# Transposing the second half of x between the low-rank products of v and o, with staggered 4-bit passes

### What does this kernel compute?

```python
x = x + _layernorm(_L0_attn_ref(_layernorm(x), ...))
# inside _L0_attn_ref, x is the normed input
w = NF4[codes].reshape(O, I // 64, 64) * scales[:, :, None]
def _lin_lora(x, W, A, B):
    return x @ W.T + (x @ A.T) @ B.T
attn = (q + k + v) / 3.0              # three _lin_lora of x
x1 = x + o                            # o: _lin_lora of attn
g, u = ...                            # two _lin_lora of x1, 1792 wide
d = ...                               # _lin_lora of silu(g) * u
return x1 + d
```

### What does the change do?

Only the opening of the first layer changes. The six passes of units 2 to 7 are laid out by a list, `early_lines`, instead of pair by pair. Of x, only the first four tiles are transposed ahead of the m products through the ring `main`; the other four go as two pairs through the ring `lora`, the first pair behind the low-rank products of units 4 and 5, the second between `first_half` and `second_half`. Their split (`x_high`, `x_low`) follows behind `w_high(4)`. The low-rank factors are split after nine lines instead of twelve (`lora_high`), and `lora_low` comes ahead of the first `scaled`. `w_high(4)` comes after 35 lines instead of 39, `w_high(5)` after 41 instead of 42. From quarter step 14 on VectorE's program is the old one, apart from the last two tiles of x.

```diff
--- before.py
+++ after.py
@@ -292,12 +292,12 @@
             return [psum[:, i, :] if each == 1 else psum[:, i:i + each, :] for i in range(first, first + count * each, each)]
 
         j_hf = [(j, hf) for hf in range(HF) for j in range(KC)]
-        main = [("T", tt) for tt in range(TT)] + [("m", *t) for t in j_hf] + [("o", *t) for t in j_hf]
+        main = [("T", tt) for tt in range(4)] + [("m", *t) for t in j_hf] + [("o", *t) for t in j_hf]
         for oc in range(OC):
             for hf in range(HF):
                 main += [("g", oc, hf), ("u", oc, hf)]
         ring_main = Ring(S, "main", banks(0, 4), main)
-        ring_lora = Ring(S, "lora", banks(4, 2, 2), range(4, N_HU))
+        ring_lora = Ring(S, "lora", banks(4, 2, 2), [4, 5, ("T", 4), ("T", 6)] + list(range(6, N_HU)))
 
         ring_d = Ring(S, "down", banks(0, 2), range(TT))
         ring_b = Ring(S, "mix", banks(2, 3), range(TT))
@@ -425,10 +425,18 @@
             first_lines += [(i, 1), (i + 2, 0)]
         first_lines += [(NCH - 2, 1), (NCH - 1, 1)]
 
+        EARLY_Q = 14
+        early_lines = [(0, 2), (0, 3), (1, 2), (1, 3), (2, 2), (2, 3), (3, 2), (3, 3), (4, 2), (0, 4), (4, 3), (1, 4),
+                       (5, 2), (2, 4), (5, 3), (3, 4), (0, 5), (4, 4), (1, 5), (5, 4), (2, 5), (0, 6), (3, 5), (1, 6),
+                       (4, 5), (2, 6), (5, 5), (3, 6), (0, 7), (4, 6), (1, 7), (5, 6), (2, 7), (3, 7), (4, 7), (5, 7)]
+        assert sorted(early_lines) == [(i, n) for i in range(NCH) for n in range(2, 8)]
+
         def line_count(i, n):
 
             if n < 2:
                 return first_lines.index((i, n)) + 1
+            if n < 8:
+                return len(first_lines) + early_lines.index((i, n)) + 1
 
             first = n - n % 2
             return NCH * first + i * len(duo(n // 2)) + n % 2 + 1
@@ -682,6 +690,13 @@
                     ring_main.wait_full(act, ("u", 1, HF - 1))
                 high(hu_weight(n, 0), WB[n % 8].rearrange("p (k o) -> p k o", k=2), 1.0, S("w_high"))
 
+            def x_high(tt):
+
+                pair = ("T", tt - tt % 2)
+                ring_lora.wait_full(act, pair)
+                high(XT[0][:, :, P * tt:P * tt + P], ring_lora.at(pair)[:, tt % 2, :].rearrange("p (k t) -> p k t", k=KC), 1.0,
+                     S("At_high"))
+
             def x_deviation(tt):
 
                 act.wait_ge(S("Ax_stat"), 2 * tt + 2)
@@ -693,24 +708,36 @@
             act.wait_ge(S("table"), 1)
             for qq in range(4 * STEPS_A):
                 p, q = qq // 4, qq % 4
-                chain = [(i, n) for i in range(NCH) for n in duo(p)] if p else first_lines
-                for i, n in chain[q * len(chain) // 4:(q + 1) * len(chain) // 4]:
+                if p == 0:
+                    lines = first_lines[3 * q:3 * q + 3]
+                elif p < 4:
+                    lines = early_lines[3 * qq - 12:3 * qq - 9]
+                else:
+                    chain = [(i, n) for i in range(NCH) for n in duo(p)]
+                    lines = chain[q * len(chain) // 4:(q + 1) * len(chain) // 4]
+                if qq == 8:
+                    for tt in range(4, 8):
+                        x_deviation(tt)
+                for at_line, (i, n) in enumerate(lines):
+                    if at_line == 2 and qq == 11:
+                        w_high(4)
+                    if at_line == 2 and qq == 13:
+                        w_high(5)
                     line(i, n)
-                if qq == 12:
-                    w_high(4)
-                if qq == 13:
-                    w_high(5)
                 if q == 1 and p > 3:
                     for n in duo(p - 1):
                         w_high(n)
+                if qq == 2:
+                    lora_high()
                 if qq == 3:
-                    lora_high()
-                for half in range(2):
-                    for tt in range(4 * half, 4 * half + 4):
-                        if qq == 3 + half:
-                            x_deviation(tt)
-                        if qq == 6 + 4 * half:
-                            t_high("A", tt, ring_main, ("T", tt))
+                    for tt in range(4):
+                        x_deviation(tt)
+                if qq == 6:
+                    for tt in range(4):
+                        t_high("A", tt, ring_main, ("T", tt))
+                if qq in (12, 14):
+                    for tt in range(qq - 8, qq - 6):
+                        x_high(tt)
                 for _, j, hf in inner_at.get(qq, []):
                     ring_main.wait_read(act, ("u", j, hf))
                     high(H16[0][:, j, 512 * hf:512 * hf + 512], HFULL[:, (j * HF + hf) % 4, :], 1.0, S("h_high"))
@@ -986,41 +1013,59 @@
                 ring_lora.wait_full(dve, n)
                 V.tensor_tensor(v, ring_lora.at(n), v, ALU.add).then_inc(ring_lora.free(n), 1)
 
-            for n in duo(0):
+            def x_low(tt):
+
+                pair = ("T", tt - tt % 2)
+                cols_ = slice(P * tt, P * tt + P)
+                dve.wait_ge(S("At_high"), tt + 1)
+                low(XT[1][:, :, cols_], ring_lora.at(pair)[:, tt % 2, :].rearrange("p (k t) -> p k t", k=KC), 1.0,
+                    XT[0][:, :, cols_], ring_lora.free(pair) if tt % 2 else S("Ax_low"))
+
+            for n in range(4):
                 warp(n)
-            for qq in range(4 * STEPS_A):
+            for tt in range(4):
+                x_moments(tt)
+            warp(4)
+            lora_low()
+            scaled(0)
+            scaled(1)
+            for tt in range(4):
+                x_norm(tt)
+            for tt in range(4, 8):
+                x_moments(tt)
+            warp(5)
+            for tt in range(4):
+                t_low("A", tt, ring_main, ("T", tt))
+            scaled(2)
+            for tt in range(4, 8):
+                x_norm(tt)
+            scaled(3)
+            warp(6)
+            scaled(4)
+            add_lora(4)
+            w_low(4)
+            warp(7)
+            for tt in (4, 5):
+                x_low(tt)
+            scaled(5)
+            add_lora(5)
+            w_low(5)
+            warp(8)
+            for qq in range(EARLY_Q, 4 * STEPS_A):
                 p, q = qq // 4, qq % 4
-                if q == 0 and p != 1:
+                if q == 0:
                     for n in duo(p - 1):
                         scaled(n)
-                        if n == 5:
-                            w_low(4)
-                        if n >= 4:
-                            add_lora(n)
-                if qq == 3:
-                    warp(4)
-                    for n in duo(0):
-                        scaled(n)
-                if q in (1, 2) and qq != 5:
+                        add_lora(n)
+                if q in (1, 2):
                     for n in duo(p + 1)[q - 1:q]:
                         warp(n)
-                if qq == 13:
-                    w_low(5)
                 if q == 1 and p > 3:
                     for n in duo(p - 1):
                         w_low(n)
-                if qq == 4:
-                    lora_low()
-                for half in range(2):
-                    for tt in range(4 * half, 4 * half + 4):
-                        if qq == 2 + half:
-                            x_moments(tt)
-                        if qq == 4 + 2 * half:
-                            x_norm(tt)
-                for half in range(2):
-                    for tt in range(4 * half, 4 * half + 4):
-                        if qq == 6 + 4 * half:
-                            t_low("A", tt, ring_main, ("T", tt))
+                if qq == 14:
+                    for tt in (6, 7):
+                        x_low(tt)
                 for _, j, hf in inner_at.get(qq, []):
                     i = j * HF + hf
                     dve.wait_ge(S("h_high"), i + 1)
@@ -1392,35 +1437,50 @@
                     ins = mm(ring_main.at(("m", j, 0)), l, r, start=False, stop=(i == 5))
                 ins.then_inc(ring_main.full(("m", j, 0)), 1)
 
-            for qq in range(4 * STEPS_A):
+            def x_pair(tt):
+
+                pair = ("T", tt)
+                ring_lora.wait_free(pe, pair)
+                for i in range(2):
+                    pe.wait_ge(S("Axn"), tt + i + 1)
+                    for k in range(KC):
+                        ins = nc.tensor.transpose(ring_lora.at(pair)[:, i, P * k:P * k + P],
+                                                  XN_A[:, (tt + i) % 4, P * k:P * k + P], IDF)
+                ins.then_inc(ring_lora.full(pair), 1)
+
+            for tt in range(4):
+                pe.wait_ge(S("Axn"), tt + 1)
+                transposes(ring_main, ("T", tt), XN_A[:, tt, :])
+            qk_sum(4, 0)
+            qk_sum(5, 1)
+            for n in (4, 5):
+                qk_sum(n, n - 2)
+                lora(n)
+            x_pair(4)
+            for qq in range(EARLY_Q - 1, 4 * STEPS_A):
                 p, q = qq // 4, qq % 4
-                if qq in (5, 9):
```

(18 more changed lines are left out.)

### Where does the old version spend its time?

The page is one execution under the profiler, slowest core; times in us unless marked ns, Lnnn a source line. Parts: engine busy times, 40 slices in busy tenths (PEclk is TensorE's granted clock), DMA queues, the critical chain, the costliest instruction groups (busy, mean ns, idle before and its releaser), DMA issues.

```text
span 818.6 us, 10552 instructions
## 1 busy us (share of the span) xinstructions
PE 736.6 (90%) x4046; PEld 346.8 (42%) x4046; DVE 610.6 (75%) x1072; ACT 415.8 (51%) x572; POOL 5.6 (1%) x18
## 2 busy tenths in 40 slices
PE   0559999999999799999779899999898999999996
PEld 0324444444444355554545335333234444444442
DVE  7987989999973666654688677667958686666766
ACT  7998999999983411111101444545661332232322
POOL 0100000000000000000000000000000000000000
PEclk9979999999999899999869999999998999999998
DMA  9952212312514202008022902000440000000000
GB/s 331 256 145 73 80 65 77 104 52 72 142 44 159 102 2 28 1 17 140 4 27 58 206 2 104 2 2 1 155 155 1 1 14 14 1 13 14 14 14 26
DMA packets 22937, 55.59 MB, mean 68 GB/s; under 512 B 4312, under 2 KB 11800, under 8 KB 20616
## 3 DMA queue, kind: packets, MB, share of 16 engines
q1 hardware_dynamic: 22312, 51.89, 21.8%
q0 software_dynamic: 576, 3.03, 1.5%
HBM read 49.38 MB, written 5.54 MB: 67 GB/s over the span
## 4 chain that ended last, share of the span: by engine, by line
PE 70%; DVE 15%; ACT 8%; DMA 3%; issue 3%; SPq 1%; DVEq 0%; ACTq 0%
PE psum L1342 39%; PE psum L1551 7%; ACT arena L662 6%; PE psum L1510 4%; PE psum L1633 4%; DVE arena L1119 3%; DVE arena L910 3%; PE psum L1474 3%; PE psum L1593 3%; PE psum L1618 2%; ACT arena L648 2%; PE psum L1333 2%; PE psum L1511 1%; DVE arena L1183 1%; PE psum L1620 1%
## 5 line engine op out<-in xcount | busy, mean ns | idle before, releaser
L1342 PE MATMUL psum<-arena 128*128 128x512 f16 (+3 forms) x1984 | 385.7, 352 | 2.6 <-DVE arena L910 1.5
L1342 PEld LDWEIGHTS psum<-arena 128*128 128x128 f16 x1984 | 178.3, 98 | 204.7 <-issue 6.7
L662 ACT ACTIVATE arena<-arena 128x1024 f32<-128x1024 f32 x174 | 171.1, 1059 | 5.2 <-DVE arena L928 5.1
L1119 DVE TENSOR_REDUCE arena<-psum 128x1 f32<-128x512 f32 (+3 forms) x176 | 107.7, 638 | 41.6 <-PE psum L1511 40.0
L825 ACT ACTIVATE arena<-psum 128x1024 f32<-128x1024 f32 x80 | 80.5, 1023 | 73.4 <-PE psum L1620 36.9
L648 ACT ACTIVATE arena<-psum 128x512 f16<-128x512 f32 (+1 forms) x74 | 39.8, 568 | 138.0 <-PE psum L1333 63.1
L910 DVE SCALAR_TENSOR_TENSOR arena<-psum,arena 128x512 f16<-128x512 f32 (+1 forms) x74 | 45.9, 642 | 69.0 <-ACT arena L648 68.9
L1510 PE MATMUL psum<-arena 80*128 80x128 f16 (+3 forms) x256 | 72.2, 322 | 10.0 <-DVE arena L1119 7.9
L859 ACT ACTIVATE arena<-arena 128x512 f32<-128x512 f32 x64 | 45.4, 720 | 60.5 <-DVE arena L1266 60.4
L1551 PE MATMUL psum<-arena 128*128 128x512 f16 (+1 forms) x370 | 75.6, 356 | 0.0
L1333 PE MATMUL psum<-arena 128*128 128x128 f32 x160 | 26.0, 308 | 42.9 <-DVE arena L970 29.8
(11 more groups left out here) (103 smaller groups left out, 661.9 us busy)
## 6 DMA issues: line engine op xcount, KB each, us to landing
arena<-in_w_e SPq DMA_DIRECT2D x8, 1024.0 KB, 4.9
arena<-in_codes_gu SPq DMA_DIRECT2D x14, 512.0 KB, 4.2
arena<-in_codes_attn SPq DMA_DIRECT2D x8, 512.0 KB, 11.0
arena<-in_x SPq DMA_DIRECT2D x4, 1024.0 KB, 8.7
arena<-q_half SPq DMA_DIRECT2D x32, 128.0 KB, 4.7
arena<-in_codes_down SPq DMA_DIRECT2D x7, 512.0 KB, 5.0
arena<-in_scales_down SPq DMA_DIRECT2D x14, 256.0 KB
q_half<-arena SPq DMA_DIRECT2D x16, 128.0 KB, 1.9
```

The lines of the kernel that those rows point to most:

```text
L662: nc.scalar.activation(WB[n % 8], WB[n % 8], ACT.Prelu, bias=bias, scale=scale, alpha=slope).then_inc(S("line"), 1)
L1119: V.tensor_reduce(MX[:, tt, h:h + g], ring.at(key)[:, 0:g * w].rearrange("p (g w) -> p g w", g=g), AX_X, ALU.max).then_inc(ring.free(key), 1)
L1342: ins = mm(dst, l, r, start=(i == 0), stop=(i == len(pairs) - 1))
```

### How long did it take before?

| | |
|---|---|
| time, median of 3 runs | 820.67 us (818.62 to 821.53) |
| time of the profiled execution | 820.43 us |
| span of the profile | 818.6 us |
| TensorE busy | 736.6 us (90%) |
| VectorE busy | 610.6 us (75%) |
| ScalarE busy | 415.8 us (51%) |

### What was expected?

ScalarE was taken to bound the first 55 us, TensorE the rest. 5.9 us moved ahead, less about 1 us transposes, 1 to 2 us VectorE, 1 us unit 7, left about 3 us: 817.7 from 820.67 us, range 814.5 to 821.0.

### Did it help?

The kernel needs nearly the same time, 0.35% more.

The changed kernel takes 823.27 us (median of 16 runs, 818.97 to 827.06), the kernel before, measured beside it, 820.62 us (817.66 to 822.77). The ratio is 1.0035 with a 95% interval of 1.002 to 1.005: slower by 2.65 us by the medians, by about 2.9 us by the ratio. The profiled execution of the changed kernel took 822.48 us, its span is 820.7 us.

What follows compares the result with a forecast made beforehand.

Steps and rivals of the forecast that it cites:

- 5.9 us of work from in front of v's split: ScalarE's queue ahead of v's first split: four passes and four splits of x leave, 4 x 0.97 + 2.05 = 5.9 us.
- 1 us to eight transposes: TensorE, between the halves of the m products: eight transposes cost about 1 us, at most double at half clock.
- 1 to 2 us to VectorE: VectorE has to keep pace in the opening; its staggered queue probably gives 1 to 2 us back.
- 1 us to the low-rank product of unit 7: Later in the opening, unit 7's low-rank product waits for the split of the last x tile, put at another 1 us.
- ScalarE's 3.41 us ahead of the first m result: ScalarE's idle time before the first m result should vanish; its 3.41 us was said to agree with the gain of about 3 us.
- without a gap up to v's split: In the first 55 us ScalarE is the limit, running gapless up to the split of v's first unit at 53.12 us.
- TensorE stayed full behind the opening: From the m products on TensorE stays full, one hole at 110 to 120 us, so bringing them forward should keep its gain.
- The strongest way to the other side: Low-rank factors or x's second half late, TensorE waits between halves and at unit 7: 823 us; slower by over 0.3%, chance 0.13.

Runs made afterwards that it cites:

- the second measurement: The changed kernel, unaltered, run once more beside the other follow-up kernels on the same chip: 823.21 us, ratio 1.0048 to the kernel before.

### Why was the prediction wrong?

The forecast was 817.7 us, 3 us less than before, with a range of 814.5 to 821.0 us; the changed kernel took 823.27 us, slower by 0.35% (0.2 to 0.5%).

- **The main cause.** The split of v's first unit, which the m products need, waits in the changed kernel for the low-rank factors, which go out to DRAM and back. The change splits these factors 5.5 us earlier (VectorE's part at 20.85 instead of 26.36 us), but in three traces of kernels with this opening TensorE's first low-rank product could start only at 45.65, 47.36 and 48.71 us, against 49.05 us before. So v's split came at 48.90, 50.62 and 51.96 us, not at the 46.12 us at which ScalarE was ready for it. With v's low-rank products freed of the trip (the low-rank part of v is then missing from the result) the split came at 46.82 us, and the kernel took 819.57 us where the changed kernel, measured beside it, took 823.21 us. The loss is not one of TensorE's clock: in the second measurement, at the same mean granted clock of 0.966, the changed kernel took 823.1 us on average and the kernel before 820.15 us, five executions each.
- **Why that makes it slower, not only less fast.** The passes and splits that were taken out of the way are done behind v's split, and lengthen the way from there to VectorE's eighth split of x1, for which TensorE's next products wait, from 58.11 to 62.57 us. On this way ScalarE makes 46 passes and 20 splits of PSUM tiles instead of 42 and 16, which is 5.9 us more work, and idles 1.77 instead of 3.41 us: together 4.3 of the 4.46 us. The change pays 4.46 us and breaks even only if v's split starts at 53.12 - 4.46 = 48.66 us or sooner. As the split followed TensorE's first low-rank product by 3.25 us, the factors had to land by 45.4 us. In none of the three traces did they, and the eighth split of x1 came 0.2 to 3.3 us late.
- **Why the factors are late.** From the start of VectorE's part of their split to the first low-rank product it took 22.7 us before. Had it stayed so, the product would have started at 43.5 us (20.85 + 22.7), in time; in the three traces it took 24.8, 26.5 and 27.8 us. The factors' loads run beside those of the 4-bit codes of units 8 to 11. With these held back until the factors were there, the longest landing of the trip was 9.5 us, against 13.9 to 17.6 us in the five traces that have the same opening and did not hold them back; the first low-rank product started at 41.77 us, v's split at 46.63 us, and the kernel took 820.18 us, a ratio of 1.0009 instead of 1.0035 and 1.0048. This trace is of another chip, but the longest landing of the kernel before was 11.1 us there and 11.2 us in its first trace, which speaks against the chip as the cause. The factors are moved by GpSimd's queue and the codes by SyncE's. The Trainium skill, DMA: Bandwidth & Descriptors, section "Issuing engines are not separate DMA queues", says that transfers started by different engines end up on the same 16 DMA engines and interleave there. The 9.5 us without the codes beside the factors, against 13.9 us or more with them, agree with it.
- **The step that failed.** The forecast took 5.9 us of work from in front of v's split, gave back 1 us to eight transposes, 1 to 2 us to VectorE and 1 us to the low-rank product of unit 7, and kept 3, the upper end of the 1.9 to 2.9 us that this leaves. The trip of the factors has no term in this sum: it asks whether ScalarE and VectorE keep pace, and takes v's split to come as soon as they do. Late factors stood only among the ways to the other side. The row that answers this is in the trace of before: TensorE's low-rank products at 49.05 us, behind 5.14 us of waiting for the factors. From there VectorE's addition to v's unit followed at 50.79 us and was done by 52.0 us, 1.1 us ahead of the split at 53.12 us. A gain of 6 us could not come out of 1.1 us of slack unless the factors came 5 us sooner too. The change does split them 5.5 us sooner, but the way to the first low-rank product grew by 2.1 to 5.1 us. The kernel before with v's products freed of the trip kept its time (ratio 1.0, 0.9982 to 1.0017), which shows that there the trip was hidden.
- **A term of the wrong size.** Even with the factors in time the opening gains 2.0 us, not 3: 111.23 - 109.22 with the codes held back. The step was to count ScalarE's 3.41 us ahead of the first m result as won; it idles 1.37 + 0.40 us in new places, 1.37 of them for v's second unit, whose scaling VectorE does only after two tiles of x. The forecast saw its 3 us confirmed by these 3.41 us; that agreement was chance.
- **The shared banks.** The forecast put 1 us on the wait of unit 7's low-rank product, which now shares PSUM banks with the transposed pairs of x, for the split of x's last tile. TensorE waited 2.79 us there, but with the low-rank products of units 6 and 7 put behind the m products the way from v's split to the eighth split of x1 shortened only from 62.57 to 62.06 us. The median time fell more, by 1.6 us to 821.58 us, and by 1.6 us again, from 819.57 to 817.98 us, where v's products were freed of the trip as well; in both cases the intervals overlap. In the trace with v's products freed of the trip TensorE stood still behind that wait and then ran at a granted clock of 0.50 (twelve matmuls in 3.78 instead of 2.75 us), which shows one way in which it can cost more than 0.5 us. How much of the loss lies here, 0.5 or 1.6 us, stays open.
- **What was right.** ScalarE did become ready sooner, by 7.0 us, and TensorE stayed full behind the opening. That is more than the 5.9 us of the forecast, and part of it is that ScalarE did not run without a gap up to v's split, as the forecast has it: in the kernel before it waited three times for VectorE between 24 and 27 us, 1.52 us together, and these waits are gone. The m products started at 52.85, 54.35 and 55.58 us in the three traces, against 55.61 us, so of this lead between 2.8 us and nothing arrived. The strongest way to the other side that the forecast named, late factors, 823 us, has the right cause, and the 0.13 for a slower kernel was far too low. That its number fits is in part luck: it puts the loss on TensorE's waits between the halves and at unit 7, while the factors cost most ahead of the first half, at v's split.
- **What stays open.** A shift of the opening explains the medians of five of the seven kernels measured against the one before within 0.8 us. In the first pair of traces it explains 0.24 of 2.65 us, which fits if that execution had an early landing by chance: its longest, 13.9 us, is the shortest of five traces, and the second trace of the same kernel shows 3.3 us. With the codes held back the trace gains 2.0 us and the median is 1.1 us over that of before (-0.8 to +2.2 us by the interval). The traced execution was at 817.46 us one of the fast ones of that kernel. Part of the rest goes with TensorE's clock: the kernel before ran 9 of its 23 executions at a mean granted clock of 0.971 or more, the kernel with the codes held back 1 of 12; at 0.964 the latter took 821.0 us on average (four executions) and the kernel before 822.1 us (six). Whether the change makes the higher clock rarer, or chance did, is not shown, and neither is a time below that of the kernel before with all work done.

### What carries over to other kernels?

Before work is moved out of the way of a step, list everything that step waits for, and the time at which each of these is ready in the trace: the smallest slack, here 1.1 us, is all that the move can win until the next one moves too. Work that is moved from in front of a step to behind it is paid on the way from that step to the next one that everything waits for, so the gain is the difference of two stretches and not the work moved. A transfer that has just become critical competes with bulk loads that nobody waits for yet; holding those back for some microseconds is a change of one line. Here this won back the lost time, and no time below that of the kernel before was shown.

### What did the runs show of the hardware?

- The same kernel had its factors 3.06 us apart in two executions (45.65 and 48.71 us), with the same program up to there. Two more, on one chip and with the same program up to there, had them at 47.36 and 48.71 us. One pair of traces is not enough where transfers beside bulk loads set the pace.
- The 24 matmuls of the first half took 5.34 us in the changed kernel and 7.29 us before, where TensorE had stood still for 3.21 us ahead of them. In two kernels without the trip for v, whose programs are the same up to there, TensorE stood still for 1.35 us each time, and the 24 matmuls took 5.34 us in one and 7.03 us in the other, so the idle time alone does not tell it. The granted clock (after POOL's busy time) of the stretches in which they began, first before, then changed:

```profile
54.00:58.00 4.00, 2.39 (x6) 0.87 (x7) 3.73 (x4) 4.00 (x6) 0.00 (x0) 0.50 0.49 166
```

```profile
52.00:56.00 4.00, 4.00 (x24) 2.30 (x23) 3.32 (x5) 4.00 (x6) 0.00 (x0) 1.00 0.00 0
```

  The Trainium skill, TensorE: Matmul & The Clock Gate, section "What's actually happening", says that the number of matmuls at the lower clock at a kernel's start differs from run to run of one kernel. The 5.34 and 7.03 us show such a spread in the middle of a kernel.
- Behind the eighth split of x1, where all of these kernels have the same program, the traces took 704.5 to 709.2 us. The two shortest, 704.5 and 706.4 us, are of the two executions with a mean granted clock of 0.973; the other six had 0.962 to 0.966 and took 707.4 to 709.2 us. A difference of 2 us in a single pair of traces therefore says little of the code there.
